# Gated linear attention with a quantised FFN on eight cores: a fourth staging slot for weight pieces and another order of work in the first head

## The edit

There are four staging slots in place of three; room comes from `junk`, the output of Square that nobody reads. Square now writes into the `og` slot that VectorE fills a step later, and so waits for that slot's store. In the head, TensorE multiplies zeros until xT comes. Wq and Wk of the first head have semaphores of their own, K of that head goes to the banks `O`, the second head's gate stands between Q and K, and V of the first three chunks is made ahead of the first G. ScalarE loads the tables of Exp and Silu ahead of use and copies V between the second head's gate functions. VectorE takes Q ahead of the second head's scans, and the small loads of SyncE are in another order.

```diff
-        junk = mem[:, 37376:37888]
-        wst = [f32(37888, 1024), f32(39936, 1024), f32(53248, 1024)]
+        wst = [f32(37888, 1024), f32(39936, 1024), f32(53248, 1024), f32(35840, 1024)]
...
-                if p >= 3:
-                    sem, val = used(p - 3)
+                if p >= 4:
+                    sem, val = used(p - 4)
                     e.wait_ge(s[sem], val)
...
                 for p in PIECES[g]:
                     store_piece(p)
-                    load_piece(p + 3)
+                    load_piece(p + 4)
...
+                dst = R[i] if i < 2 else O[i - 2] if q == 0 else R[i - 2]
+                if i >= 2 and q > 0:
                     e.wait_ge(s["ve_q"], 4 * q + i - 1)
...
+            def warm(n):
+                for _ in range(n):
+                    e.matmul(out=psc[:], lhsT=vt[0][:, 0:128], rhs=vt[0], start=True, stop=True)
+            e.wait_ge(s["ve_z"], 2)
+            warm(36)
             e.wait_ge(s["wg1"], 16)
             low_rank(0)
...
             gate(0, 1)
-            e.wait_ge(s["ac_e"], 1)
-            gate(1, 0)
-            e.wait_ge(s["ac_e"], 2)
-            gate(1, 1)
-            e.wait_ge(s["wqk0"], 32)
-            for i in range(4):
-                q_or_k(0, i)
+            warm(3)
+            e.wait_ge(s["wq0"], 16)
+            q_or_k(0, 0)
+            q_or_k(0, 1)
+            for oo in range(2):
+                e.wait_ge(s["ac_e"], oo + 1)
+                gate(1, oo)
+            e.wait_ge(s["wk0"], 16)
+            q_or_k(0, 2)
+            q_or_k(0, 3)
+            e.wait_ge(s["wv0"], 16)
+            for g in range(3):
+                if g < 2:
+                    e.wait_ge(s["ve_q"], g + 1)
+                else:
+                    e.wait_ge(s["ac_v"], 1)
+                for k in range(8):
+                    mm = e.matmul(out=R[g % 2][:], lhsT=xT[0][:, k * 512 + g * 128:k * 512 + (g + 1) * 128],
+                                  rhs=wv[:, k * 512:(k + 1) * 512], start=(k == 0), stop=(k == 7))
+                mm.then_inc(s["pe_v"], 1)
...
+            e.activation(out=col(C_T0 + 1), in_=col(C_NH), func=AF.Exp)
             gate_in(0)
             gate_out(0, (0, 1))
             gate_in(1)
-            gate_out(1, (0, 1))
+            for g in range(3):
+                if g < 2:
+                    gate_out(1, (g,))
+                e.wait_ge(s["pe_v"], g + 1)
+                e.activation(out=vt[g], in_=R[g % 2][:], func=AF.Copy, bias=0.0).then_inc(s["ac_v"], 1)
+            e.activation(out=col(C_T0 + 1), in_=col(C_NH), func=AF.Silu)
...
-                    e.activation(out=junk, in_=O[u % 2][:], func=AF.Square, scale=1.0 / math.sqrt(512.0),
+                    if u >= 4:
+                        e.wait_ge(s["so%d" % (u % 4)], 16 * (u // 4))
+                    e.activation(out=og[u % 4], in_=O[u % 2][:], func=AF.Square, scale=1.0 / math.sqrt(512.0),
                                  accum_out=col(C_SSQ + u % 4)).then_inc(s["ac_ss"], 1)
...
-            for i in range(4):
-                scan(i // 2, i % 2)
+            scan(0, 0)
+            scan(0, 1)
             q_out(0, 0)
             q_out(0, 1)
+            scan(1, 0)
+            scan(1, 1)
             k_out(0, 0)
             k_out(0, 1)
```

More of the change, by code:

```diff
@@ L33 @@
 SEMS = """
-const nbl kfcl mskl wg1 wg2 wg2c lorl lorb xta0 xta1 xt0 xt1 wqk0 wqk1 wqk2 wqk3 wv0 wv1 wv2 wv3 wg_0 wg_1 wg_2 wg_3
-ql0 ql1 ql2 qs0 qs1 so0 so1 so2 so3 sc_dma wo_l bpj_l wpl
+const nbl kfcl mskl wg1 wg2 wg2c lorl lorb xta0 xta1 xt0 xt1 wq0 wk0 wqk1 wqk2 wqk3 wv0 wv1 wv2 wv3 wg_0 wg_1 wg_2 wg_3
+ql0 ql1 ql2 ql3 qs0 qs1 so0 so1 so2 so3 sc_dma wo_l bpj_l wpl
 wf0 wf1 wf2 wf3 wf4 wf5 wf6 wf7 og2_0 og2_1 og2_2 og2_3 og1_0 og1_1 og1_2 og1_3 xd0 xd1 xd2 xd3
@@ L218, in build_program @@
         og = [mem[:, 33280 + i * 512:33280 + (i + 1) * 512] for i in range(4)]
-        scm = [mem[:, 36864 + i * 128:36864 + (i + 1) * 128] for i in range(4)]
-        junk = mem[:, 37376:37888]
-        wst = [f32(37888, 1024), f32(39936, 1024), f32(53248, 1024)]
+        scm = [mem[:, 35328 + i * 128:35328 + (i + 1) * 128] for i in range(4)]
+        wst = [f32(37888, 1024), f32(39936, 1024), f32(53248, 1024), f32(35840, 1024)]
         qb = [mem[:, 41984 + i * 1024:41984 + (i + 1) * 1024] for i in range(2)]
@@ L255, in _ @@
             e.dma_start(out=col(C_NLN16, 3), in_=w["kfc"][:, :]).then_inc(s["kfcl"], 16)
+            e.wait_ge(s["wg2"], 16)
+            for r in range(1, 4):
+                e.dma_start(out=wgk2[32 * r:32 * r + 16, :], in_=wgk2[0:16, :]).then_inc(s["wg2c"], 16)
             e.dma_start(out=msk0, in_=kb[:, 256:768]).then_inc(s["mskl"], 16)
@@ L260, in _ @@
             e.dma_start(out=col(C_BFC, 32), in_=w["bfc"][:, :]).then_inc(s["const"], 16)
-            e.wait_ge(s["wg2"], 16)
-            for r in range(1, 4):
-                e.dma_start(out=wgk2[32 * r:32 * r + 16, :], in_=wgk2[0:16, :]).then_inc(s["wg2c"], 16)
             def load_piece(p):
@@ L267, in load_piece @@
                     return
-                if p >= 3:
-                    sem, val = used(p - 3)
+                if p >= 4:
+                    sem, val = used(p - 4)
                     e.wait_ge(s[sem], val)
                 kind, n = KINDS[p]
-                dst = wst[p % 3]
+                dst = wst[p % 4]
                 if kind in ("af", "qf"):
@@ L279, in load_piece @@
                 elif kind == "bf":
-                    dst, src = wst[p % 3][0:16, :], w["BfcT"][:, n * 1024:(n + 1) * 1024]
+                    dst, src = wst[p % 4][0:16, :], w["BfcT"][:, n * 1024:(n + 1) * 1024]
                 else:
-                    dst, src = wst[p % 3][32:48, :], w["BpjT"][:, :]
-                e.dma_start(out=dst, in_=src).then_inc(s["ql%d" % (p % 3)], 16)
+                    dst, src = wst[p % 4][32:48, :], w["BpjT"][:, :]
+                e.dma_start(out=dst, in_=src).then_inc(s["ql%d" % (p % 4)], 16)
             def store_piece(p):
@@ L318, in _ @@
                 if g == 8:
-                    for p in range(3):
+                    for p in range(4):
                         load_piece(p)
@@ L434, in _ @@
                 e.dma_start(out=wq[:, h * 2048:(h + 1) * 2048],
-                            in_=w["Wq"][:, h * 2048:(h + 1) * 2048]).then_inc(s["wqk%d" % h], 16)
+                            in_=w["Wq"][:, h * 2048:(h + 1) * 2048]).then_inc(s["wqk%d" % h if h else "wq0"], 16)
                 e.dma_start(out=wk[:, h * 2048:(h + 1) * 2048],
-                            in_=w["Wk"][:, h * 2048:(h + 1) * 2048]).then_inc(s["wqk%d" % h], 16)
+                            in_=w["Wk"][:, h * 2048:(h + 1) * 2048]).then_inc(s["wqk%d" % h if h else "wk0"], 16)
                 e.dma_start(out=wv[:, h * 4096:(h + 1) * 4096],
@@ L448, in state_k @@
                 e.wait_ge(s["ve_q"], 16 * t + 4 * h + 4)
+                if g == 0:
+                    e.wait_ge(s["ac_eq"], 6)
                 i = nst(g) - 1
@@ L530, in low_rank @@
                     if t == 0 and k % 4 == 0:
+                        if k == 4:
+                            warm(8)
                         e.wait_ge(s["xta%d" % (k // 4)], 16)
@@ L546, in q_or_k @@
                 wt = wq if i < 2 else wk
-                if i >= 2:
+                dst = R[i] if i < 2 else O[i - 2] if q == 0 else R[i - 2]
+                if i >= 2 and q > 0:
                     e.wait_ge(s["ve_q"], 4 * q + i - 1)
                 for k in range(8):
-                    mm = e.matmul(out=R[i % 2][:], lhsT=wt[:, o * 1024 + k * 128:o * 1024 + (k + 1) * 128],
+                    mm = e.matmul(out=dst[:], lhsT=wt[:, o * 1024 + k * 128:o * 1024 + (k + 1) * 128],
                                   rhs=xT[t % 2][:, k * 512:(k + 1) * 512], start=(k == 0), stop=(k == 7))
@@ L613, in _ @@
                     x0 = xT[t % 2]
[L614 to L624, removed]
+                    if g >= 3:
+                        if qk_last:
+                            e.wait_ge(s["ve_q"], 4 * nq - 1)
+                        else:
+                            e.wait_ge(s["ac_v"], g)
+                        if t == 0 and c == 0:
+                            e.wait_ge(s["wv%d" % h], 16)
+                        for k in range(8):
+                            mm = e.matmul(out=R[0][:], lhsT=x0[:, k * 512 + c * 128:k * 512 + (c + 1) * 128],
+                                          rhs=wv[:, h * 4096 + k * 512:h * 4096 + (k + 1) * 512],
+                                          start=(k == 0), stop=(k == 7))
+                        mm.then_inc(s["pe_v"], 1)
                     if g in T1_AT:
@@ L635, in _ @@
                         lora(pq)
-                    if qk_last:
+                    if g == 0:
+                        e.wait_ge(s["ac_v"], 2)
+                    elif qk_last:
                         e.wait_ge(s["ve_q"], 4 * nq)
@@ L828, in _ @@
                     gate_out(GK_AT[u], (0,))
-                if g < NS:
+                if 3 <= g < NS:
```

(23 more changed lines are left out.)

## The program it belongs to

```python
q, k = heads(h @ Wq), heads(h @ Wk)          # 4 heads of 256
v, g = heads(h @ Wv), heads(h @ Wg)          # 4 heads of 512
gk = log_sigmoid(h @ Wgk1 @ Wgk2 + bgk2) / 16
# per head: S_t = diag(exp(gk_t)) S_{t-1} + k_t^T v_t ;  o_t = (q_t / 16) S_t
o = gated_linear_attention(q, k, v, gk)
o = o * rsqrt(mean(o * o) + 1e-5) * g_norm_w * silu(g)
x = layernorm(x + o @ Wo)
# fake_quant: round(w / s) * s with s = max|w| / 127 over the whole matrix
h = gelu(x @ fake_quant(W_fc).T + b_fc + 2 * (x @ A_fc.T) @ B_fc.T)
h = h @ fake_quant(W_proj).T + b_proj + 2 * (h @ A_proj.T) @ B_proj.T
y = layernorm(x + h)
```

## Where the time went without the edit

| | |
|---|---|
| time, median of 3 | 2036.21 us (2036.2 to 2038.23) |
| profiled execution, its time | 2034.72 us |
| its span on the slowest core | 2033.1 us |
| TensorE (PE) busy | 1987.2 us, 98% |
| VectorE (DVE), ScalarE (ACT), GpSimd (POOL) busy | 869.8, 771.8, 528.0 us |
| PE busy, 0 to 50 us | 28.98 us |
| PE busy, 400 to 600 us | 97.25 + 95.99 of 200 us |
| DMA share and rate, 0 to 50 us | 0.95, 156 GB/s |
| store of an og slot, median from issue to landing | 4.4 us |

### Its profile

One profiled execution on the slowest core, in us unless ns is written; L12 is line 12 of the kernel. 1 busy time (PEld: TensorE's weight loads), 2 busy tenths in 40 slices (PEclk: granted clock), 3 DMA queues, 4 the chain that ended last, 5 costly groups with the idle time before them and its releaser, 6 DMA issues.

```text
span 2033.1 us, 31507 instructions; the slowest of 8 cores (2027.3 to 2033.1 us)
## 1 busy us (share of the span) xinstructions
PE 1987.2 (98%) x9552; PEld 896.2 (44%) x9552; DVE 869.8 (43%) x1411; ACT 771.8 (38%) x1267; POOL 528.0 (26%) x723
## 2 busy tenths in 40 slices
PE   5999999999999999999999999999999999999998
PEld 2444444444444444444444444444444444444443
DVE  2567777777777777655102212320321223113202
ACT  3567655666666766640412104003022031040130
POOL 3322233222232223224700050330500501404200
PEclk9999999999999999999999999999999999999999
DMA  9947563657545454578447065173380570651631
GB/s 157 177 145 184 162 177 110 168 168 194 170 148 143 128 134 130 165 188 197 129 125 186 1 166 145 39 177 96 87 195 29 137 174 11 166 135 52 177 103 63
DMA packets 193840, 276.46 MB, mean 136 GB/s; under 512 B 111392, under 2 KB 136224, under 8 KB 191200
## 3 DMA queue, kind: packets, MB, share of 16 engines
q1 hardware_dynamic: 189776, 253.04, 45.1%
q0 software_dynamic: 3904, 21.40, 6.5%
HBM read 215.83 MB, written 54.53 MB: 133 GB/s over the span
## 4 chain that ended last, share of the span: by engine, by line
PE 92%; DMA 3%; DVE 2%; ACT 2%; issue 1%; DVEq 0%; POOL 0%; SPq 0%; ACTq 0%; POOLq 0%
PE r L778 22%; PE r L723 11%; PE r L550 10%; PE r L643 10%; PE r L621 9%; PE o L746 7%; PE r L746 7%; PE pt L746 3%; PE psc L746 3%; PE r L693 2%; PE o L673 2%; DMA mem<-WfcT 1%; PE o L678 1%; DMA wts<-Wk 1%; PE o L760 1%
## 5 line engine op out<-in xcount | busy, mean ns | idle before, releaser
L887 ACT ACTIVATE mem<-r,cols 128x512 bf16<-128x512 f32 x256 | 198.9, 777 | 798.3 <-PE r L778 798.3
L778 PE MATMUL r<-mem,wts 128*128 128x512 bf16 x2048 | 443.5, 379 | 0.6 <-ACT mem L887 0.6
L778 PEld LDWEIGHTS r<-mem,wts 128*128 128x128 bf16 x2048 | 200.3, 98 | 242.4 <-issue 1.0
L485 POOL TENSOR_SCALAR lnc<-lnc 128x1 f32<-128x1 f32 x64 | 33.1, 517 | 831.5 <-DVE lnc L1041 732.9
L643 PE MATMUL r<-wts,mem 128*128 128x512 bf16 x1024 | 242.6, 380 | 3.6 <-DVE mem L920 2.6
L621 PE MATMUL r<-wts,mem 128*128 128x512 bf16 x1024 | 241.9, 379 | 0.0
L550 PE MATMUL r<-mem,wts 128*128 128x512 bf16 x1024 | 236.1, 385 | 4.7 <-DVE mem L912 2.2
L723 PE MATMUL r<-wts,mem 128*128 128x512 bf16 x1024 | 222.2, 379 | 0.0
L1060 DVE TENSOR_TENSOR mem<-r,mem 128x512 f32<-128x512 f32 x64 | 44.2, 691 | 376.3 <-PE r L723 376.3
L746 PE MATMUL r<-mem 128*128 128x512 bf16 x640 | 190.8, 379 | 0.8 <-DVE mem L1078 0.8
L746 PE MATMUL o<-mem 128*128 128x512 bf16 x640 | 190.6, 379 | 0.6 <-DVE mem L1078 0.6
(11 more groups left out here) (95 smaller groups left out, 2108.9 us busy)
## 6 DMA issues: line engine op xcount, KB each, us to landing
mem<-wpj_s SPq DMA_DIRECT2D x120, 512.0 KB, 3.6
mem<-WfcT SPq DMA_DIRECT2D x64, 512.0 KB, 4.9
mem<-WpjT SPq DMA_DIRECT2D x64, 512.0 KB, 4.2
og_s<-mem SPq DMA_DIRECT2D x128, 128.0 KB, 4.4
mem<-xin SPq DMA_DIRECT2D x32, 512.0 KB, 7.1
y<-mem SPq DMA_DIRECT2D x31, 512.0 KB, 5.2
mem<-Wo SPq DMA_DIRECT2D x16, 512.0 KB, 5.6
wfc_s<-mem SPq DMA_DIRECT2D x32, 256.0 KB, 3.0
```

Of the source, the lines that this page charges most:

```text
L778: mm = e.matmul(out=R[o % 2][:], lhsT=wfc[:, k * 4096 + o * 128:k * 4096 + (o + 1) * 128], rhs=x1T[:, k * 512:(k + 1) * 512], start=(k == ...
L887: e.activation(out=h1[:, o * 512:(o + 1) * 512], in_=R[o % 2][:], func=AF.Gelu, scale=col(C_SF), bias=col(C_BFC + o)).then_inc(s["ac_h"], 1)
```

## Timing with the edit

About level: a run takes 0.35% less time than it did.

| | before | after |
|---|---|---|
| time, median of 7 runs each | 2037.84 us | 2030.86 us |
| ratio after to before, 95% interval | | 0.9965, 0.9954 to 0.9976 |
| profiled execution, its time | 2034.72 us | 2030.42 us |
| its span on the slowest core | 2033.1 us | 2028.5 us |

The change made the kernel faster by about 7 us. Some executions, before and after alike, fall into a state in which one die runs at a lower clock; the medians count them, while the ratios and every comparison of traces leave those runs, or the cores of such a die, out.

A forecast was written before the change was run, and what follows sets the result against it. The prediction took TensorE to bound the kernel, busy 1987 of 2033 us. It summed 6 us from the head and 3 us from the fourth slot to 9 us, forecasting 2027 us, range 2022 to 2032.

The forecast's parts named there:

- 6 us from the head: Start of the kernel: the second head should start at about 42 us instead of 48.28, 6 us won.
- 3 us from the fourth slot: Quantising steps of W_fc: a fourth staging slot lets loads start earlier, about 3 us won.
- the work behind keeps TensorE full: Behind the changed stretches: TensorE stays full, so what the change wins there should reach the end.
- zeros would hold TensorE's pace: Head, Q and K: multiplying zeros should hold TensorE at full pace, about 3.9 us less.
- K in its own banks would end the wait between Q and K: Head, between Q and K: banks of its own for K end the 2.24 us wait for VectorE.
- the floor of the head: Head: the weights' transfer sets the limit, Wk landing at about 22 us, Wv and Wg at 28 and 34 us.
- the forecast head: Head: three V fit between the weights' landings, G follows, and the second head starts at about 42 us.
- the three G with their small matmuls: Head, behind Wg's landing at 34 us: these take about 7 us; the loaded silu table saves about 1.3 us.
- The mechanism of the slot: Quantising steps: the 4.68 us load starts about half a step earlier; ScalarE waits for it, the merge holds TensorE 6.5 us.
- the chain that makes the scale: Quantising steps: TensorE's longest wait, 3.1 us, is given to the chain of the scales, and stays.
- The feared loss: Square waits for its og slot's store: 0.15 us in each of 124 steps, 18.6 us, ending about 2046; slower 0.04.

## Review

### Why the prediction was right in its total and wrong in its parts

The forecast was 2027 us, 6 us from the head and 3 us from the fourth slot, with a range of 2022 to 2032 us. Measured were 2030.86 us, a gain of 7 us. **The main cause is the fourth staging slot**: with the slot alone the kernel before took 2029.86 us, ratio 0.9970, against 0.9965 for the whole change; the new head alone took 2035.78 us, which is the time of before. The total came out near by luck: the head gave some 6 us less and the slot some 3 us more than forecast, two errors of opposite sign.

That the work behind keeps TensorE full, so that what is won reaches the end, was right. From the last low-rank product of W_fc to the end, before and after both take 1383.7 us.

That zeros would hold TensorE's pace, and that K in its own banks would end the wait between Q and K, fits what was measured: the 16 matmuls of Q and those of K took 3.62 us each after the change, on all cores, against 5.86 and 5.23 us before, and Q started at 18.39 instead of 22.03 us. No run left out the zeros or the banks alone, so that each did its share is argued, not shown.

The step that failed is the floor of the head: "the second head should start at about 42 us". It took Wv and Wg, two transfers of the weights' queue estimated to land at 28 and 34 us, for the last that the first G (the first gate product of head 0) waits for. They were well estimated: the first V started at 27.5 to 29.1 us, and where Wg was waited for, in a run whose small loads were in the order of before, it came at 33.2 to 35.2 us. But the same diff moved five small loads of SyncE behind its wait for Wgk2, so that they were issued at 8 to 11 us, among the weights' traffic. The semaphore `const`, for which TensorE waits ahead of the first G, counts four of them. The last, 16 KB of `bfc`, took 27.7 us, against 11.0 when issued at the start, and landed at 38.5 us. The first G began at 38.9 us, and TensorE, which had stood still, ran it at a lower clock on seven of eight cores (a granted 0.62 on core 0): its 8 matmuls took 2.38 to 3.57 us there instead of 1.89. The second head started at 48.5 us on the median core, where before the change it had started at 47.7. With nothing but these loads put first again, the changed kernel started the second head at 43.0 us and took 2025.63 us, ratio to before 0.9943. That is the forecast head but for 1 us: the three G with their small matmuls took 8.5 us there, and not 7. The forecast's sum put nothing down for the reordering, though the change names it. `bfc` isn't even used in the head: it is the bias of the FFN.

The mechanism of the slot, that an earlier load spares ScalarE its wait and TensorE the wait behind it, was right, and its term of 3 us too small. ScalarE's wait for pieces of W_fc fell from 18.2 to 1.5 us on one core, and TensorE's wait for the merge behind it from 6.9 to 3.2 us; the longest wait that is left, 3.0 us, falls at the chain that makes the scale, as forecast. Over the eight cores the median of TensorE's wait fell from 6.8 to 3.3 us, 3.5 us, close to the forecast's 3. But the stretch of the W_fc pieces became shorter by 5.6 us, and the steps ahead of it by 1.0 us. The term had counted the waits alone. Two cores at the same full clock show what else went: from the first to the last product of W_fc, a core of the kernel before took 235.7 us, 228.55 of them busy in 1156 matmuls, and one of the changed kernel 230.4 us, 227.15 busy in 1158. So 3.9 us of that difference are idle time and 1.4 us busy time, which no list of waits shows. By an estimate from the same traces, 1.2 of the 1.4 us are overlap between neighbouring matmuls that seven more waits took away, at 0.17 us each; no run tried that. In the steps ahead of the W_fc pieces, G's wait for VectorE's product of K, 0.3 to 2.6 us with a median of 1.2 us before, fell to 0.3 us on every core. All this goes with the slot and not with the head: with the slot alone the two stretches took 232.3 and 361.6 us, with the whole change 231.6 and 361.6, and before 237.2 and 362.6.

The feared loss, Square waiting for the store of its og slot in every step, did not come: with the slot alone the kernel has that wait in its code and was faster by 6 us, and no core waited for such a store at all. But in the whole change it does come once: near 112 us ScalarE waited for a store for 0.8 to 1.6 us on five cores of the changed kernel, and for 2.7 to 5.9 us on all eight with the small loads first. From 105 to 118 us TensorE waited for nothing in the changed kernel and for 0.5 to 3.1 us on seven cores with the small loads first; whether Square's wait causes this was not tried.

### What to carry to other kernels

Where one semaphore counts several loads, its wait ends with the slowest of them; keep what is needed late, here a bias of 16 KB, out of a semaphore that the start waits for. A load's place in the order of issues can matter more than its size while big transfers run (here the same 16 KB took 27.7 or 11.0 us), so look in a diff at every moved load, and not only at the large ones. A deeper prefetch can be worth more than the waits listed on the bounding engine (here 6.6 us against 3.5), so cut the span at instructions that both kernels share, on every core, before a gain is put down to the part of a change that looks largest.

### What the runs showed of the hardware

In the head of this kernel small loads took long beside big ones. The five that SyncE issued from 8.0 to 10.9 us in the changed kernel took 10.7, 14.9, 20.2, 26.0 and 27.7 us to land, in their order, on a queue of their own, while the weights' queue kept the DMA engines busy (share 0.95 of the first 50 us). Issued at the start, the same five took 4.2, 3.6, 3.8, 8.2 and 11.0 us. The Trainium skill, "DMA: Bandwidth & Descriptors", section "Queues, rings and completion order", says that each DMA engine takes turns between the queues that have work for it, one packet at a time. The trace agrees in that the small loads did get on, one after the other, beside the weights; no run here shows the turns themselves.

TensorE's granted clock fell after it had stood still in the head. On core 0 of the changed kernel it stood 3.08 us ahead of the first V; windows of 4 us (busy time of each engine, then clock, DMA share, GB/s) show the clock:

```profile
24.00:28.00 4.00, 1.89 (x9) 0.68 (x7) 2.86 (x4) 3.03 (x7) 0.00 (x0) 1.00 0.98 169
28.00:32.00 4.00, 3.02 (x8) 1.14 (x9) 0.92 (x2) 0.06 (x1) 2.37 (x4) 0.67 0.95 153
...
40.00:44.00 4.00, 3.59 (x15) 1.50 (x14) 0.50 (x2) 0.60 (x1) 1.18 (x2) 0.63 1.00 165
```

A mean of 0.67 is part of the window at the lower of the two levels, 1.2 GHz, and part at 2.4 GHz. The three V took 7.03 us there. With the small loads first, the stand was 2.00 us on core 0, the clock stayed at 1.00, and the three V took 5.34 us. The length of the stand alone does not settle it: core 5 of the changed kernel stood 3.28 us ahead of its first V and took 5.34 us for the three, while with the small loads first one core had stood 2.09 us and took 7.03.
